# Two heads in a group of 32 rows, scores in two halves, and new instruction lists

**Trace summary.** One profiled execution on the slowest core, in us unless ns is written; L12 is line 12 of the kernel. 1 busy time (PEld: TensorE's weight loads), 2 busy tenths in 40 slices (PEclk: granted clock), 3 DMA queues, 4 the chain that ended last, 5 costly groups with the idle time before them and its releaser, 6 DMA issues.

```text
span 326.8 us, 9952 instructions
## 1 busy us (share of the span) xinstructions
PE 267.3 (82%) x3518; PEld 246.9 (76%) x3518; DVE 216.8 (66%) x622; ACT 190.9 (58%) x584; POOL 192.0 (59%) x209
## 2 busy tenths in 40 slices
PE   0057888999999999985307999998999999999940
PEld 0056777888888888864207999998999999999940
DVE  1577999798989897573665877889765444444310
ACT  1218787989898989882203544555776555555510
POOL 5678557677777565327036365547766666663450
PEclk9999999999999999999555999999999999999995
DMA  3671003513533131312713132333742224431000
GB/s 84 218 306 35 19 26 104 150 43 114 155 100 107 38 101 30 104 33 84 271 45 104 13 59 46 55 59 65 210 90 46 51 46 60 60 50 19 2 1 0
DMA packets 18288, 26.20 MB, mean 80 GB/s; under 512 B 6560, under 2 KB 14464, under 8 KB 18240
## 3 DMA queue, kind: packets, MB, share of 16 engines
q1 hardware_dynamic: 10944, 17.29, 16.3%
q0 software_dynamic: 7296, 8.28, 13.5%
HBM read 19.64 MB, written 7.01 MB: 82 GB/s over the span
## 4 chain that ended last, share of the span: by engine, by line
PE 57%; DVE 11%; POOL 9%; ACT 9%; issue 7%; DMA 3%; DVEq 0%; POOLq 0%; ACTq 0%
PE bank L1094 21%; PE bank L1335 20%; ACT probs L510 6%; PE bank L1117 3%; PE bank L1088 3%; PE bank L1135 3%; POOL xn L382 2%; POOL rstd L374 2%; PE bank L1089 2%; DMA h<-in_word,ids_sb 2%; POOL xn L391 2%; DVE negmax L787 2%; POOL h L357 2%; DVE t_lo L728 1%; ACT probs_t L519 1%
## 5 line engine op out<-in xcount | busy, mean ns | idle before, releaser
L459 POOL DMA_INDIRECT out<-y,idx_out x34 | 55.5, 1633 | 48.2 <-DVE y L1042 45.2
L1335 PE MATMUL bank<-e,stage 128*128 x408 | 73.9, 331 | 1.6 <-DVE yb L1038 1.6
L597 ACT ACTIVATE stage<-bank,b_sb 128x128 f32<-128x128 f32 x204 | 56.8, 368 | 22.4 <-PE bank L1094 22.4
L1335 PEld LDWEIGHTS bank<-e,stage 128*128 128x128 f32 x408 | 65.5, 191 | 2.1 <-issue 2.1
L1094 PE MATMUL bank<-xg_hi,w 128*128 128x128 f16 x612 | 62.1, 222 | 0.0
L1094 PE MATMUL bank<-xg_lo,w 128*128 128x128 f16 x408 | 60.2, 222 | 0.0
L510 ACT ACTIVATE probs<-bank,negmax 128x128 f32<-128x128 f32 x192 | 53.7, 408 | 4.1 <-DVE negmax L787 4.0
L1094 PEld LDWEIGHTS bank<-xg_hi,w 128*128 128x128 f16 x612 | 52.9, 99 | 0.4
L1038 DVE TENSOR_TENSOR yb<-bank,b_sb 128x192 f32<-128x192 f32 x34 | 12.2, 357 | 49.6 <-PE bank L1335 47.5
L577 ACT ACTIVATE xg_hi<-bank 128x256 f16<-128x256 f32 x34 | 13.1, 384 | 52.9 <-PE bank L1089 52.9
L447 POOL DMA_INDIRECT xg<-xrows,idx_in x34 | 35.5, 1044 | 14.1 <-issue 9.4
(11 more groups left out here) (199 smaller groups left out, 655.0 us busy)
## 6 DMA issues: line engine op xcount, KB each, us to landing
w_f<-in_wexp SPq DMA_DIRECT2D x8, 768.0 KB, 4.5
e<-in_wexp SPq DMA_DIRECT2D x8, 576.0 KB, 4.6
out<-h SPq DMA_DIRECT2D x16, 96.0 KB, 1.7
xrows<-xn SPq DMA_DIRECT2D x16, 96.0 KB, 1.7
stage<-in_wqkvp SPq DMA_DIRECT2D x2, 576.0 KB, 4.3
b_sb<-in_b SPq DMA_DIRECT2D x1, 768.0 KB, 4.4
xg<-xrows,idx_in POOLq DMA_INDIRECT x34, 2.9
out<-y,idx_out POOLq DMA_INDIRECT x34, 3.6
```

The lines of the kernel that those rows point to most:

```text
L459: pool.indirect_dma_start(out=out, out_offset=bass.IndirectOffsetOnAxis(ap=idx_out[:, o:o + 1], axis=0), in_=y[:, o % YB, :], in_offset=No ...
L597: ins = act_e.activation(act[:, par, f * P:(f + 1) * P], bank[:, 2 * par + half, (f % 3) * P:(f % 3 + 1) * P], ACT.Gelu, bias=b1_sb[:, ds( ...
L1335: ins = pe.matmul(to, act[:, 1 - par, c * P:(c + 1) * P], wide(e_2[:, ds(found[o], 1), c * D:(c + 1) * D]), start=(c == 0), stop=(c == FC ...
```

**Starting point.**

| | before |
|---|---|
| median of 3 runs | 329.1 us (328.22 to 329.14) |
| the profiled execution's own time | 328.67 us |
| its span | 326.8 us |
| busy PE / DVE / ACT / POOL, share of the span | 82% / 66% / 58% / 59% |
| mean granted clock of TensorE | 0.95 |

**Reference program.**

```
h = layernorm(word[ids] + pos + type[types]) * gamma + beta       # 16 sequences x 128 tokens x 192
q, k, v = split(layernorm(h) @ w_qkv.T)                           # 12 heads of 16
probs = softmax(q @ k.T * 16 ** -0.5)                             # per head, 128 x 128
h = h + (probs @ v) @ w_proj.T + b_proj
# then: two routers of 4 experts each, by argmax; expert f(x) = gelu(x @ W1 + b1) @ W2 + b2
# every token goes through a common expert; those over a capacity of 512 also through a unique one
out = h + common + dropped * unique
```

**Change tried.** Two heads now share the 32 rows of a group: both are in the query, and the key eviction masks the rows of the other head by zero. Eight heads lie in the first block and four in the second, whose keys are stored twice, so there are two blocks of queries and keys in place of three. The key eviction is two instructions (one writes the first block twice under two masks). Scores are made in two halves, banks 0 and 1 and banks 2 and 3, of six heads each; the lists of all four engines are in another order. The heads come out in the order of HEAD, and the projection's weights are laid out to match.

```diff
+QW = 2 * P
+HEAD = (0, 2, 4, 6, 1, 3, 5, 7, 8, 10, 9, 11)
-        low_heads = sb("low_heads", [P, 1], F32)
+        masks = sb("masks", [P, CH], F32)
-        AC = 2 * QC + D + D
+        AC = 2 * QW + D + D
-        q_sb = sb("q_sb", [P, 2, QC], F32)
+        q_sb = sb("q_sb", [P, 2, QW], F32)
...
 # POOL
             def body(i):
-                if i < -1:
+                if i < -2:
                     return
-                if within(i + 4, NT + LAG):
-                    roots(i + 4)
-                if within(i + 3, NT):
-                    first_norm(i + 3)
-                if 3 <= i + 7 < NT:
-                    word_rows(i + 7)
-                if within(i - 2, NT):
-                    second_norm(i - 2)
                 if within(i + 6, NT):
                     embedding(i + 6)
+                if within(i + 5, NT + LAG):
+                    roots(i + 5)
+                if within(i + 4, NT):
+                    first_norm(i + 4)
+                if 6 <= i + 9 < NT:
+                    word_rows(i + 9)
+                if within(i - 1, NT):
+                    second_norm(i - 1)
 # ACT
-                    act_e.activation(q_sb[:, n % 2, :], bank[:, Q_BANK, 0:QC], ACT.Copy,
-                                     scale=low_heads[:, :]).then_inc(s_q, 1)
+                    act_e.activation(q_sb[:, n % 2, :], bank[:, Q_BANK, 0:QW], ACT.Copy,
+                                     scale=UN * SCORE).then_inc(s_q, 1)
             def body(i):
                 exps(i - 1, 0)
-                attended(i - 2)
-                exps(i - 1, 1)
+                halves_hi(i)
                 exps(i - 1, 3)
                 exps(i - 1, 2)
-                queries(i)
                 turned(i - 1, 1)
                 turned(i - 1, 0)
+                queries(i)
+                turned(i - 1, 3)
                 turned(i - 1, 2)
-                turned(i - 1, 3)
-                halves_hi(i)
                 rows_hi(i + 1)
+                exps(i, 1)
+                attended(i - 1)
                 second_rows(i - 4)
 # DVE
-                    upto(dve, s_S[RG - 1], n - 1)
-                    dve.tensor_scalar(k_sb[:, n % 2, :], bank[:, T_BANK, 0:QC], UN, None, ALU.mult).then_inc(s_k, 1)
+                    upto(dve, s_S[1], n - 1)
+                    dve.tensor_tensor(k_sb[:, n % 2, 0:QW].rearrange("p (c k) -> p c k", c=2),
+                                      bank[:, T_BANK, 0:P].unsqueeze(1).broadcast_to([P, 2, P]),
+                                      masks[:, 0:2].unsqueeze(2).broadcast_to([P, 2, P]), ALU.mult).then_inc(s_k, 1)
+                    dve.tensor_scalar(k_sb[:, n % 2, QW:], bank[:, T_BANK, P:QW], masks[:, 2:3], None,
+                                      ALU.mult).then_inc(s_k, 1)
             def body(i):
+                stats_of_e(i + 3)
+                bn_aggr(0, i + 3, (i + 3) % 2, s_rs, i + 3 - 1)
+                bn_aggr(2, i - 3, (i - 3 + LAG) % 2, s_xn2, i - 3 - 1)
+                logits_out(i - 5)
+                bn_aggr(1, i + 2, (i + 2 + 1) % 2, s_xn, 2 * (i + 2 - 1))
...
+                maxima(i, 1)
+                rows_lo(i + 1)
...
+                maxima(i, 0)
+                values_out(i)
+                maxima(i, 3)
+                maxima(i, 2)
+                type_rows(i + 4)
+                keys_out(i + 1)
+                scaled(i + 3)
...
+                embedded(i + 3)
                 normalised(i - 1)
                 halves_lo(i)
+                residual(i - 2)
                 stats_of_h(i + 3)
                 stats_of_h2(i - 2)
...
 # PE
-            def scores(n):
+            def scores(n, half):
...
+                    pair = (2 * half, 2 * half + 1)
+                    for r in pair:
                         upto(pe, s_PTe[r], n)
                     for c in range(CH):
                         cols = slice(c * P, (c + 1) * P)
-                        for r in range(RG):
+                        of = c // 2 * P
+                        for r in pair:
                             rows = slice(32 * r, 32 * r + 32)
-                            ins = pe.matmul(bank[:, r, cols], q_sb[rows, n % 2, cols], k_sb[rows, n % 2, cols],
+                            ins = pe.matmul(bank[:, r, cols], q_sb[rows, n % 2, of:of + P], k_sb[rows, n % 2, cols],
                                             start=True, stop=True)
-                            if c == CH - 1:
-                                ins.then_inc(s_S[r], 1)
+                    ins.then_inc(s_S[half], 1)
             def heads_of(base_col, b, done):
-                for c in range(CH):
+                for c in range(2):
             def body(i):
-                turn(i - 1, 3)
-                turn(i - 1, 2)
-                values_of(i)
-                embedded_t(i + 1, True)
-                attended_t(i - 2, False)
-                scores(i)
                 second_t(i - 4)
                 weighted(i - 1)
+                scores(i, 1)
                 keys_of(i + 1)
+                turn(i, 1)
+                queries_of(i + 1)
                 turn(i, 0)
                 turned_back(i - 1)
-                queries_of(i + 1)
-                turn(i, 1)
+                values_of(i + 1)
+                embedded_t(i + 2, True)
+                turn(i, 3)
+                turn(i, 2)
+                attended_t(i - 1, False)
+                scores(i + 1, 0)
```

More of the change, by code:

```diff
@@ L238, in build @@
         s_v, s_h2 = sem("s_v"), sem("s_h2")
-        s_S = [sem(f"s_S{r}") for r in range(RG)]
+        s_S = [sem(f"s_S{half}") for half in range(2)]
         s_max = [sem(f"s_max{r}") for r in range(RG)]
@@ L411, in _ @@
             word_rows(5)
-            embedding(4)
+            word_rows(6)
             for table, pattern, base, each in ((iota_s, [[1, P]], 0, 0), (iota_t, [[1, TC]], 0, 0),
@@ L483, in _ @@
             act_e.wait_ge(s_warm, 1)
-            act_e.wait_ge(s_dconst, 1)
             def piece_hi(n):
@@ L613, in _ @@
             dve.wait_ge(s_v, 1)
-            dve.tensor_scalar(low_heads[:, :], low_heads_i[:, :], UN * SCORE / HD, None, ALU.mult).then_inc(s_dconst, 1)
+            dve.tensor_scalar(masks[:, 1:2], low_heads_i[:, :], UN / HD, None, ALU.mult).then_inc(s_dconst, 1)
+            dve.tensor_scalar(masks[:, 0:1], low_heads_i[:, :], -UN / HD, UN, ALU.mult, ALU.add).then_inc(s_dconst, 1)
+            dve.wait_ge(s_dconst, 2)
+            for c in range(2):
+                rows = slice(c * (P // 2), (c + 1) * (P // 2))
+                dve.tensor_copy(masks[rows, 2:3], masks[rows, c:c + 1]).then_inc(s_dconst, 1)
+            dve.wait_ge(s_dconst, 4)
             dve.memset(mv[:, :, :, :].rearrange("p a m c -> p (a m c)"), 1.0).then_inc(s_zero, 1)
@@ L784, in maxima @@
                 if within(n, NT):
-                    dve.wait_ge(s_S[r], n + 1)
+                    dve.wait_ge(s_S[r // 2], n + 1)
                     upto(dve, s_P[r], n)
@@ L809, in body @@
             def body(i):
+                stats_of_e(i + 3)
[3 more added lines that the diff above has]
+                bn_aggr(1, i + 2, (i + 2 + 1) % 2, s_xn, 2 * (i + 2 - 1))
+                if i == -1:
+                    split_lo(0, 2 * QW)
+                    split_mix(0, 2 * QW)
+                maxima(i, 1)
+                rows_lo(i + 1)
+                if i == -1:
+                    split_lo(2 * QW, AC)
+                    split_mix(2 * QW, AC)
+                maxima(i, 0)
[5 more added lines that the diff above has]
+                scaled(i + 3)
                 if i == -2:
                     first_rows()
[L812 to L817, removed]
+                embedded(i + 3)
                 normalised(i - 1)
-                type_rows(i + 4)
-                scaled(i + 3)
                 halves_lo(i)
-                embedded(i + 3)
-                stats_of_e(i + 4)
+                residual(i - 2)
                 stats_of_h(i + 3)
-                residual(i - 2)
-                bn_aggr(1, i + 3, (i + 3 + 1) % 2, s_xn, 2 * (i + 3 - 1))
                 stats_of_h2(i - 2)
[L828 to L837, removed]
                 if i in (-1, 0, 1):
@@ L1104, in _ @@
             a0l, a1l = t_lo[:, DX:DX + P], t_lo[:, DX + P:]
-            def scores(n):
+            def scores(n, half):
                 if within(n, NT):
                     pe.wait_ge(s_q, n + 1)
-                    pe.wait_ge(s_k, n + 1)
-                    for r in range(RG):
+                    pe.wait_ge(s_k, 2 * (n + 1))
+                    pair = (2 * half, 2 * half + 1)
+                    for r in pair:
                         upto(pe, s_PTe[r], n)
@@ L1141, in embedded_t @@
                     if first:
-                        upto(pe, s_k, clip(n, NT))
+                        upto(pe, s_k, 2 * clip(n, NT))
                         upto(pe, s_Tlo, n)
@@ L1153, in attended_t @@
                     if first:
-                        upto(pe, s_k, clip(n + 3, NT))
+                        upto(pe, s_k, 2 * clip(n + 3, NT))
```

(14 more changed lines are left out.)

**Estimate beforehand.** The prediction took TensorE to bound the attention stage, with its own work about even after the change; the new order was to gain 0.3 us a step, 16 x 0.3 = 4.8 us, giving 324.5 us, range 317 to 332.

**Effect.** The kernel needs nearly the same time, 0.5% more.

The kernel with the change takes 330.25 us (median of 12 runs, 329.46 to 331.18), beside 328.72 us before (12 runs, 327.55 to 329.14): a ratio of 1.005, with a 95% interval of 1.0038 to 1.0063. It is slower by about 1.5 us. The profiled execution took 329.82 us, its span is 328.1 us, and the mean granted clock is 0.954.

The account below looks back on a forecast made before the run.

Parts of the forecast that it names:

- the side that I gave 0.30: Whole kernel: the outcome slower than before, chance 0.30, beside 0.57 for faster and 0.13 for the same.
- TensorE sets the pace in the attention stage: Attention stage: the chain of waits runs through TensorE except for one stretch, about 7.52 us a step, 16 steps.
- The new order covers most of the gap before the keys: Before the keys: turning rows earlier, with other products between, covers most of the gap; gain taken as 0.3 us a step.
- The six rounds of scores take 1.3 to 1.5 us: Scores on TensorE: six rounds for three, up to 1.76 us, estimated 1.3 to 1.5, so 0.4 to 0.6 more.
- Keys and queries fell as forecast: Key and query products on TensorE: two blocks for three save a third, 0.34 + 0.28 = 0.62 us a step.
- about 7.0 as the limit: Attention step: VectorE's work, at about 7.0 us a step, limits what the new order can gain.
- The evictions: Query eviction (687 ns) loses perhaps 0.17 us of ScalarE; key eviction (548 ns), now two instructions, adds perhaps 0.1 of VectorE.
- The strongest way to the other side: Attention steps: scores double, 0.88 us more against 0.62 less, order covers nothing; 16 x 0.26 = 4 us added, 333 us.

**Why the prediction was wrong.**

I forecast 324.5 us, from a gain of 16 steps x 0.3 = 4.8 us (which from the 329.1 us measured before gives 324.3). The kernel took 330.25 us, 1.5 us more than the 328.72 us before: inside my range of 317 to 332 us, but on the side that I gave 0.30.

**The main cause of the outcome.** Scores made in two halves cost TensorE more than two blocks of keys and queries in place of three save it. Each half takes 0.87 us, as long as all twelve products took before, so the scores rose by about 0.87 us a step, and keys and queries fell by 0.62. TensorE's busy time rose from 7.48 to 7.67 us a step, and as it is 98.9% busy after the change, the step grew from 7.65 to 7.76 us. Tried one after the other, two heads in a row group (sharing) alone brought 328.75 to 328.12 us; scores over two row groups at a time (pairing) on top, in the old order, made it 330.61 us; the new lists ended at 330.25 us. So pairing's +2.5 us is the loss, sharing gave back 0.6, and the lists 0.4, which the intervals do not tell from nothing.

**"TensorE sets the pace in the attention stage."** This is the step that failed first. I read it from one step, 109.14 to 116.66 us, near the end of the stage; there the chain of waits of the kernel before does run through TensorE, 7.52 us a step. In the six steps ahead of it, from 63.02 to 109.14 us, it doesn't (start us, us, what; L1117 scores, L374 and L391 GpSimd's roots and second norm, L1088 transposes, L510 exponentials):

```profile
63.02 0.88 PE bank L1117 x21
...
66.22 0.89 POOL rstd L374
...
70.62 1.02 POOL xn L391
...
71.68 0.33 PE bank L1088
...
73.81 1.60 ACT probs L510 x6
...
78.39 0.87 PE bank L1117 x21
```

This round takes 15.37 us for two steps, 7.69 us a step. It goes through VectorE, GpSimd and ScalarE, and keys and queries are not on it. So taking 0.62 us off them alone left TensorE idle (busy 93.8% in place of 97.8%) while the round took 15.49 us; and at the end of the stage, where TensorE had held the step at 7.52 us, a round through ScalarE's exponentials of 7.53 us took over.

That the second half of the round, from the transposes to the scores, hung on ScalarE is shown by cutting its exponentials from three instructions a bank to one: that half fell from 6.71 us to 6.43 us in the kernel before and to 5.87 us with shared row groups, both now through TensorE's keys and queries. The times became 325.56 and 321.61 us; the 4.0 us between them are what sharing is worth then, for 0.6 with ScalarE's part as it was. The first half, through VectorE and GpSimd, stayed at 8.66 and 8.78 us; no run shortened it, so what that would be worth stays open. Sharing's 0.6 us are not in the steps: the queries of sequence 5 were copied at 58.67 us with sharing alone and at 60.44 us before, those of sequence 13 at 120.19 and 121.60 us, so its lead comes from ahead of them and shrinks in them.

**"The new order covers most of the gap before the keys."** There was hardly a gap. I read 1.23 us of the chain, in which it went through VectorE, as time in which TensorE could do more. It was busy for 59.81 of 61.16 us, so at most 0.17 us a step were free: in that stretch it was turning the second rows and making the weighted sums. A chain that leaves an engine does not say that the engine stands still. The gain of 0.3 us a step rested on this, and the step came out 0.11 us longer.

**"The six rounds of scores take 1.3 to 1.5 us."** Mis-sized. In the whole change each half takes at least 0.87 us, 1.74 us together, for 0.88 us before, where I took 0.4 to 0.6 us more as likely. My reason was that the issue of the weights already held back the twelve products; had it, six would have taken less than twelve. Only back to back, in the old order, did two pairs take 1.20 us; there the 0.32 us more made a round of waits through ScalarE 7.85 us long, and it held every step. Keys and queries fell as forecast, from 1.85 to 1.23 us.

The lists do take a link out of the chain (between 60 and 130 us ScalarE waited 5.6 us for the turned second rows before, and not at all after), but they set the halves of the scores apart, and VectorE's busy time rose from 6.80 to 7.39 us a step, where I had put about 7.0 as the limit. Two of the eight steps then run on TensorE alone, 7.6 us each, and six through VectorE and ScalarE, 7.74 us each. With one exponential a bank in the whole change, the chain stays on TensorE alone, and the step is still 7.66 us: only 1.6 us are gained, a quarter of the 6.5 us that sharing alone gained by it. What the new lists would give with four row groups side by side stays open: the one kernel that tried it had all scores late and took 347.02 us.

**The evictions.** Right. Query evictions went from 687 to 504 ns. The key eviction is 414 and 340 ns, overlapping, for 548 ns. VectorE's time a step rose by 0.08 us with shared row groups alone (54.37 to 55.00 us in eight steps), near the 0.1 forecast.

**The strongest way to the other side**, scores that double and an order that covers nothing, 333 us, had the mechanism: the scores did double. It was 3 us too high: it added 0.26 us to every step, TensorE's busy time rose by 0.19 us and its idle time fell by 0.08.

**What to carry to other kernels.**

Before counting work taken off the busiest engine as time, look whether a closed chain of waits across engines, with a part of the list on each, makes the same round in the same time; two limits that stand level hide each other, and the chain of waits shows only one. Read the chain over the whole stage: the step that I read ran through TensorE, and the six ahead of it did not. Shorten the other limit for a test, even by a form that is safe for some inputs only: what the change is then worth shows whether its gain was hidden or never there. Splitting work that runs side by side to start part of it early is paid for in width: count rounds, not products.

**What the runs showed of the hardware.**

Six score products over two row groups of 32 rows took as long as twelve over four (0.87 and 0.88 us): three products follow each other in a row group either way. Two pairs back to back took 1.20 us, less than 1.74: that the second pair starts while the first is still running is my reading, not shown by a record of its own. The Trainium skill, "TensorE: Matmul & The Clock Gate", section "Part 3: Packing small matmuls — row/col tiling", says that matmuls in distinct row groups run at the same time, so that the span is nearly that of one; the 0.87 and 0.88 us agree.

VectorE's busy time rose by 59.09 - 54.37 = 4.7 us in the eight steps, 0.6 of it with sharing alone: most came with the new lists. One of its instructions, over the embedding rows, became slower; by the tile's view (min, median, max ns, 60 to 105 us of the whole change; before, the median was 428):

```profile
L719 DVE SCALAR_TENSOR_TENSOR h<-h,mv,gamma_sb x6: 415/690/723, 60.4 to 98.8; 128x192 f32<-128x192 f32 x6
```

A second of this kind, 409 ns by its median, and a third, 444 ns by its median, stand in the timeline of the whole change, each with what GpSimd did at the time (start us, us):

```profile
113.25 0.66 DVE L710 SCALAR_TENSOR_TENSOR h<-ty,types_f,h 128x192 f32<-128x192 f32 x1
113.20 1.01 POOL L393 TENSOR_SCALAR xn<-h,mv,rstd 128x192 f32<-128x192 f32 x1
```

```profile
68.94 0.44 DVE L727 SCALAR_TENSOR_TENSOR h<-h,rstd,beta_sb 128x192 f32<-128x192 f32 x1
68.90 1.20 POOL L393 TENSOR_SCALAR xn<-h,mv,rstd 128x192 f32<-128x192 f32 x1
```

The Trainium skill, "SBUF — State Buffer", section "Summary: rules for kernel authors", says that where VectorE has two SBUF inputs and GpSimd reads SBUF, the one issued second is blocked until the first is through. These rows don't agree. At 113.25 us VectorE began second and was done at 113.91 us, GpSimd at 114.21 us by its rough span; and at 68.94 us VectorE began second, ran wholly beside the same GpSimd instruction and took 0.44 us, near the 0.42 us of the same line at 114.93 us with GpSimd idle. The 0.72 us of the first instruction (at 60.42, 76.14 and 91.38 us) fell beside GpSimd's fetch of embedding rows, but at 83.62 us it took 0.46 us beside the same fetch. So what slows VectorE in the whole change stays open, and no run tried the lists without this overlap.
